# Differential attention and experts: attention's loop written out, with double-width exponentials in its last steps

### What does this kernel compute?

```python
def _L0_attn_ref(x, Wq, Wk, Wv, Wo, ...):        # x: (2, 2048, 256), 16 heads of 16
    Q1, Q2 = jnp.split(Q, 2, axis=-1)
    K1, K2 = jnp.split(K, 2, axis=-1)
    A1 = jnp.einsum('bhqd,bhkd->bhqk', Q1, K1) * scaling
    A2 = jnp.einsum('bhqd,bhkd->bhqk', Q2, K2) * scaling
    attn = jax.nn.softmax(A1, axis=-1) - lamb * jax.nn.softmax(A2, axis=-1)
    out = jnp.einsum('bhqk,bhkd->bhqd', attn, V)
    ...
x = _layernorm(x + _L0_attn_ref(x, ...), axis=-1)
x = _layernorm(x + _L0_ffn_ref(x, ...), axis=-1)  # top 2 of 8 experts, gelu
```

### Which lines change?

The loops over the 8 turns become Python loops on all engines, so all waits are on constants. Work of the turn that doesn't exist is no longer done: its first scores, reductions, maxima, loads of Q, K and copies of V. From step 1003 on (21 steps), the banks of the scores for the maxima are free; the transposed scores of two units go into one double bank there, and one exponential of 128x1024 takes both.

```diff
+    CHUNKS, STEPS = PAIRS * RC, PAIRS * RS
...
+    PAIRED = STEPS - AHEAD + LAG
...
-            with sp.Fori(0, HALFWAY) as it:
+            for it in range(HALFWAY):
                 pair(it)
...
-            with sp.Fori(HALFWAY, PAIRS) as it:
+            for it in range(HALFWAY, PAIRS):
                 pair(it)
...
-            with pool.Fori(0, PAIRS) as it:
+            for it in range(PAIRS):
...
+            def paired_scores(step, b):
+
+                c, p, kb = step // KB % CH, step // KB // CH % 2, step % KB
+                if step == PAIRED:
+                    pe.wait_ge(max_done[b], STEPS + 1)
+                else:
+                    pe.wait_ge(exp_done, UNITS * (step - 1) + 2 * (b + 1))
+                for h in range(2):
+                    r = slice(HALF * h, HALF * h + KM)
+                    mm = nc.tensor.matmul(scores[:, b, h, :], K[p][r, b, kb * P:(kb + 1) * P], Q[p][r, c, b, :],
+                                          start=True, stop=True)
+                mm.then_inc(scoresT_ready, 2)
+
+            def transposed(it, j, lc, b):
+                step = it * RS + j + LAG
+                if PAIRED <= step < STEPS:
+                    paired_scores(step, b)
+                elif step < PAIRED:
+                    for u in range(2 * b, 2 * b + 2):
+                        scores_of(it * 4 * RS, j + LAG, u, it * RC + lc)
...
-            with pe.Fori(0, PAIRS) as it:
+            for it in range(PAIRS):
...
                         weigh(j, 0)
-                        score_pair(item, ahead // KB, ahead % KB * 2)
-                        for u in range(2):
-                            scores_of(it * 4 * RS, j + LAG, u, it * RC + lc)
+                        if item < STEPS:
+                            score_pair(item, ahead // KB, ahead % KB * 2)
+                        transposed(it, j, lc, 0)
                         weigh(j, 1)
-                        score_pair(item, ahead // KB, ahead % KB * 2 + 1)
-                        for u in range(2, 4):
-                            scores_of(it * 4 * RS, j + LAG, u, it * RC + lc)
+                        if item < STEPS:
+                            score_pair(item, ahead // KB, ahead % KB * 2 + 1)
+                        transposed(it, j, lc, 1)
...
+            def paired_exps(step):
+                for b in range(2):
+                    i = UNITS * step + 2 * b
+                    act.wait_ge(scoresT_ready, i + 2)
+                    nc.scalar.activation(probs[:, i % RING:i % RING + 2, :], scores[:, b], ACT.Exp, scale=SCALE
+                                         ).then_inc(exp_done, 2)
...
-            with act.Fori(0, PAIRS) as it:
+            for it in range(PAIRS):
                 for j in range(RS):
 
-                    act.wait_ge(pv_done, it * RS + max(j, 1))
-                    exps(it * 4 * RS, j + LAG)
+                    if it * RS + j + LAG < STEPS:
+                        act.wait_ge(pv_done, it * RS + max(j, 1))
+                        if it * RS + j + LAG < PAIRED:
+                            exps(it * 4 * RS, j + LAG)
+                        else:
+                            paired_exps(it * RS + j + LAG)
...
-            with dve.Fori(0, PAIRS) as it:
+            for it in range(PAIRS):
...
-                        maxima(item, ahead // KB, ahead % KB, between)
+                        if item < STEPS:
+                            maxima(item, ahead // KB, ahead % KB, between)
+                        elif between is not None:
+                            between()
```

More of the change, by code:

```diff
@@ L543, in pair @@
                         store_att(lc - 1)
-                    if lc == CH:
-                        load_qk(0, (it * 2 + 2) % (NB * G))
+                    if lc == CH and it < PAIRS - 1:
+                        load_qk(0, it * 2 + 2)
                     if lc == CH + 2:
@@ L548, in pair @@
                                      w2.rearrange("e (c p) d -> e p c d", p=P)[it]).then_inc(w2_loaded, 16)
-                    load_max(it * RC + lc + 2, lc + 1)
+                    if it * RC + lc + 1 < CHUNKS:
+                        load_max(it * RC + lc + 2, lc + 1)
                 store_att(RC - 1)
             HALFWAY = PAIRS // NB
-            with sp.Fori(0, HALFWAY) as it:
+            for it in range(HALFWAY):
                 pair(it)
@@ L562, in _ @@
                 sp.wait_ge(att_stored[p], 16 * PAIRS * CH + 1)
-                sp.wait_ge(max_loaded[p], MXD * (PAIRS * CH + (p == 0)) + 1)
-            sp.wait_ge(qk_loaded[0], QKD * PAIRS)
+                sp.wait_ge(max_loaded[p], MXD * PAIRS * CH + 1)
+            sp.wait_ge(qk_loaded[0], QKD * (PAIRS - 1))
             sp.wait_ge(w2_loaded, 16 * E)
@@ L591, in _ @@
             cut_maxima(1, True)
-            with pool.Fori(0, PAIRS) as it:
+            for it in range(PAIRS):
                 for lc in range(RC):
-                    if lc % CH == 0:
+                    if lc % CH == 0 and 2 * it + lc // CH + 1 < 2 * PAIRS:
                         pool.wait_ge(pv_done, it * RS + lc * KB + 1)
@@ L599, in _ @@
                         else:
-                            copy_v(0, (it * 2 + 2) % (NB * G))
-                    cut_maxima(it * RC + lc + 2)
+                            copy_v(0, it * 2 + 2)
+                    if it * RC + lc + 1 < CHUNKS:
+                        cut_maxima(it * RC + lc + 2)
         @block.tensor
@@ L643, in _ @@
                             pe.wait_ge(qk_loaded[1], QKD * (it + 1))
-                        if ahead == 0:
+                        if ahead == 0 and item < STEPS:
                             pe.wait_ge(qk_loaded[0], QKD * (it + 1))
-                        if kb == KB - LAG:
+                        if kb == KB - LAG and it * RC + lc + 1 < CHUNKS:
                             pe.wait_ge(max_loaded[(lc + 1) % 2], MXD * (it * CH + (lc + 1) // 2 + 1) + 1)
@@ L734, in _ @@
                         between = None
-                        if kb == CUT:
+                        if kb == CUT and it * RC + lc + 1 < CHUNKS:
                             between = lambda: take_maxima(it * RS + (lc + 2) * KB, lc + 1)
-                        if kb == CUT + 1:
+                        if kb == CUT + 1 and it * RC + lc + 1 < CHUNKS:
                             between = lambda: turn_maxima(it * RC + lc + 2, lc + 1, MXD * (it * CH + (lc + 1) // 2))
-                        maxima(item, ahead // KB, ahead % KB, between)
+                        if item < STEPS:
+                            maxima(item, ahead // KB, ahead % KB, between)
+                        elif between is not None:
+                            between()
 class Chain:
```

### What did one profiled run look like?

The page is one execution under the profiler, slowest core; times in us unless marked ns, Lnnn a source line. Parts: engine busy times, 40 slices in busy tenths (PEclk is TensorE's granted clock), DMA queues, the critical chain, the costliest instruction groups (busy, mean ns, idle before and its releaser), DMA issues. The chain is left out here.

```text
span 3308.3 us, 84015 instructions
## 1 busy us (share of the span) xinstructions
PE 3118.6 (94%) x29391; PEld 1438.5 (43%) x29392; DVE 2792.1 (84%) x2955; ACT 2540.9 (77%) x4691; POOL 439.5 (13%) x637
## 2 busy tenths in 40 slices
PE   8989999999999999999999999999999867999995
PEld 4423333333333333233333333333333656999995
DVE  3599999999999999999999999999999884433433
ACT  3369998999999999899989998999999532333333
POOL 3000000000000000000000000000000343555554
PEclk9989999999999999999999999999999978999998
DMA  6620101101010102101010101011010661222224
GB/s 170 153 49 9 28 22 31 27 22 28 9 31 21 28 9 42 36 15 28 21 31 9 28 21 29 19 33 28 9 31 21 220 242 29 36 37 37 35 39 121
DMA packets 100989, 151.45 MB, mean 46 GB/s; under 512 B 21808, under 2 KB 66728, under 8 KB 98828
## 3 DMA queue, kind: packets, MB, share of 16 engines
q1 hardware_dynamic: 84684, 127.43, 15.3%
q0 software_dynamic: 15904, 18.66, 3.5%
HBM read 85.74 MB, written 60.30 MB: 44 GB/s over the span
## 5 line engine op out<-in xcount | busy, mean ns | idle before, releaser
L707 DVE TENSOR_REDUCE half_max<-scores 128x2 f32<-128x1024 f32 x2062 | 2349.9, 1216 | 48.5 <-PE scores L612 43.5
L681 ACT ACTIVATE probs<-bank 128x512 f32<-128x512 f32 x4104 | 2227.1, 595 | 147.9 <-PE bank L625 81.8
L661 PE MATMUL bank<-probs,V 128*32 128x256 f32 x16384 | 1319.8, 394 | 67.0 <-ACT probs L681 39.4
L612 PE MATMUL scores<-K,Q 48*128 48x512 f16 x4124 | 812.7, 391 | 9.8 <-DVE half_max L707 5.2
L625 PE MATMUL bank<-Q,K 50*128 50x512 f16 x4104 | 794.3, 381 | 0.0
L661 PEld LDWEIGHTS bank<-probs,V 128*32 128x32 f32 x16384 | 324.6, 108 | 627.1 <-issue 541.4
L612 PEld LDWEIGHTS scores<-K,Q 48*128 48x128 f16 x4124 | 198.4, 93 | 884.4 <-DVE half_max L707 704.6
L625 PEld LDWEIGHTS bank<-Q,K 50*128 50x128 f16 x4104 | 376.4, 94 | 118.7 <-ACT probs L681 3.6
L582 POOL TENSOR_SCALAR max_parts<-row_max 128x16 f16<-128x16 f32 x65 | 16.4, 252 | 2144.9 <-DVE row_max L713 2144.9
L1557 ACT ACTIVATE h<-u 128x1024 f32<-128x1024 f32 x71 | 75.0, 1056 | 262.3 <-DVE u L1601 262.3
L1520 PE MATMUL pre<-xgT,w 128*128 128x128 f32 x2272 | 267.3, 277 | 2.3 <-ACT xgT L1551 2.3
(11 more groups left out here) (188 smaller groups left out, 1128.7 us busy)
## 6 DMA issues: line engine op xcount, KB each, us to landing
attended<-att SPq DMA_DIRECT2D x64, 256.0 KB, 2.5
W<-in_L_ffn_w_dram SPq DMA_DIRECT2D x16, 1024.0 KB, 6.7
heads<-attended SPq DMA_DIRECT2D x7, 2048.0 KB, 9.3
Q<-q_parts SPq DMA_DIRECT2D x102, 128.0 KB, 5.4
K<-k_parts SPq DMA_DIRECT2D x102, 128.0 KB, 5.9
q_parts<-parts SPq DMA_DIRECT2D x64, 128.0 KB, 2.4
k_parts<-parts SPq DMA_DIRECT2D x64, 128.0 KB, 2.8
xs<-in_L_attn_x_dram SPq DMA_DIRECT2D x8, 512.0 KB, 4.4
```

Of the source, the lines that this page charges most:

```text
L612: mm = nc.tensor.matmul(scores[:, b, h, :], Q[p][r, c, up, t * P:(t + 1) * P], K[p][r, up, kc * TC:(kc + 1) * TC], start=True, stop=True)
L661: mm = nc.tensor.matmul(banks[att_bank[s // KB]][32 * u:32 * u + 32, q], V[wp][:, wk, u // 2, :], probs[:, 4 * s % RING + u, q], start=(wk ...
L681: nc.scalar.activation(probs[:, i % RING, :], banks[tile_bank[i]][:], ACT.Exp, scale=SCALE).then_inc(exp_done, 1)
L707: nc.vector.tensor_reduce(half_max[lc % 2][:, :, up, t, kc], scores[:, b], AX.X, ALU.max).then_inc(max_done[b], 1)
```

### How fast was the old version?

| what | before |
| --- | --- |
| median of 3 runs | 3309.89 us (3305.53 to 3311.95) |
| the profiled execution's own time | 3310.02 us |
| its span | 3308.3 us |
| PE busy | 3118.6 us (94%) |
| DVE busy | 2792.1 us (84%) |
| ACT busy | 2540.9 us (77%) |
| POOL busy | 439.5 us (13%) |
| mean granted TensorE clock | 0.973 |

### What was predicted before the run?

VectorE's reductions were taken to bound attention's step at 2.26 us; removing 40 us of loop edges and 10 us in the last steps gave 3310 - 40 - 10 = 3260 us, range 3250 to 3280.

### Did it help?

Run time went down by 1.6%.

| what | before | after |
| --- | --- | --- |
| median | 3310.92 us (4 runs, 3305.53 to 3318.92) | 3258.31 us (4 runs, 3255.12 to 3261.15) |
| ratio to before | | 0.9838, 95% interval 0.9824 to 0.9853 |
| the profiled execution's own time | 3310.02 us | 3255.12 us |
| its span | 3308.3 us | 3253.4 us |
| last copy of attention's output begins at | 2587.6 us | 2534.8 us |

Of the 54.9 us between the two spans, 52.8 us are there when attention ends.

A forecast was written before the change was run, and what follows sets the result against it.

The forecast's parts named there:

- the edges: Seven jumps between turns of attention's loop: cost 40 us of VectorE's idle time, nearly all expected back once written out.
- calm stretches: Attention away from the jumps: VectorE idles 0.09 us per 50 us, explaining about 4 of its 48.5 us idle.
- The way to slower that was named: Stalls come from fetching a long program, twice as often in straight code: 86 us against 50 saved, 3346 us; slower 0.04.
- The last 23 steps: Attention's end, without reductions and first scores for a turn that never comes: 10 us saved.
- Double exponentials: Exponentials of 1024 on ScalarE, bounding 21 of the last steps: 0.9 us each, 1.8 us a step, 9.7 us saved.
- The step before: Attention's step of four units, bound by two VectorE reductions at 1.13 us each: 2.26 us.
- The last two steps and the copies of the output: Attention's end: two steps with only weighing save 1.9 us; two copies of `att` on ScalarE's path take back 1.2.
- the lower clock in the tail: TensorE may be granted a lower clock in attention's last steps, giving back about 10 us.

The follow-up runs named there:

- pe_looped: The kernel before with every engine's loop written out but TensorE's: 3308.12 us, ratio 0.9996.
- two_a_turn: The kernel before, all loops kept, with two turns' code in each loop body: 3286.11 us, ratio 0.9926.
- pe_out: The kernel before with only TensorE's loop written out, the other engines keeping theirs: 3278.6 us, ratio 0.9907.

### Why was the prediction right?

The kernel before took 3310.9 us and the changed one 3258.3 us; 3260 us had been predicted, within 3250 to 3280.

**The main cause is that TensorE no longer jumps back at the end of a turn, seven times.** With all loops written out and nothing else changed the kernel took 3271.2 us against 3310.2: 39.0 of the 52.6 us. With TensorE's loop alone written out it took 3278.6 us (31.6 us of them), with all but TensorE's 3308.1 us, which can't be told from before. The prediction summed the edges (the jumps from one turn to the next) from VectorE's idle time before its reductions, 48.5 us less what calm stretches and the start explain, and put them at 40 us. That step was right in its mechanism and within 1 us; with all loops written out 9.7 us of that idle time were left, which makes the edges 38.8 us.

**What one edge consists of.** In the kernel before TensorE stood still for 3.7 to 4.5 us at each edge (27.6 us in seven pauses) with nothing to wait for but its own instructions. Behind that the granted clock was the lower one, 0.50 of full speed (from 1393.2 to 1402.5 us, behind the pause that ended at 1393.0): eight weighing matmuls took 1.08 us instead of 0.64, a pass of half a step took 1.98 us instead of 1.13, and each such pass cost VectorE 0.75 us of waiting. Inside the loop the low clock stands at the pauses alone: from 215 to 2587 us it was 0.50 in seven stretches of 3.4 to 10.2 us, each of which begins from 2.1 us ahead of a pause's end to 0.7 us behind it, and 1.00 between them; in the changed kernel, which has no such pause, it was 1.00 from 215 to 2488 us. What lowers it no run took apart. Together VectorE lost 4.6 to 7.2 us an edge, 39.9 us in all, of which 27.5 were the pauses and 12.4 the passes at the low clock.

**It is the jump that costs, not the work at the change of groups.** With the loops kept but two turns in each body, three edges instead of seven, the kernel took 3286.1 us against 3309.1, 5.8 us for each edge that went; at the changes of groups inside the body VectorE lost 0.17 us. The loads of Q and K and the copy of V happen there as before. The way to slower that was named, a stall in straight code (3346 us), didn't happen: in the calm stretches VectorE stayed busy 49.91 of 50 us, and from 215 to 2488 us TensorE never waited more than 0.4 us for its own instructions.

**What the prediction left out:** the other engines jump too. It put the stall down to TensorE's instructions and didn't ask what stands behind it. With only TensorE's loop written out, VectorE waits 9.0 us in seven pieces of 1.2 to 1.5 us for its own instructions, ScalarE has gaps of 1.5 to 2.0 us at the same places, and the kernel is 7.4 us slower than with all loops written out. Had the change written out one engine's loop only, the sum would have been wrong by that much; as it wrote out all of them, nothing was lost.

**The last 23 steps (the tail), which lose the reductions for a turn that doesn't exist, were put at 10 us and gave 12.9 by the medians** (3271.2 with all loops written out, 3258.3 for the whole change), and 11.0 between the first and last copy of attention's output in the profiled executions (2307.7 us and 2296.7 us). There each chunk of 16 steps used to take 36.6 us from copy to copy; the last two took 33.6 and 28.4 us, 11.2 us less together. Its terms:
- Double exponentials were put at 0.9 us each, 1.8 us a step, and have a pitch of 0.912 us, 1.82 us a step. The rows gave only the upper bound, 0.97; that the chosen 0.9 came so close is in part luck. The step before was put at 2.26 us, the pitch of the reductions alone, but was 36.6 / 16 = 2.287 us. So the 21 steps gave 21 x (2.287 - 1.824) = 9.7 us, as in the sum, with both of its factors off a little.
- More than half of the tail isn't the pairing's. With single exponentials and the work of the turn that doesn't exist left out, the kernel took 3264.0 us: the step fell to 2.02 us, since the reductions no longer bound it. That part gave 3271.2 - 3264.0 = 7.2 us, the pairing 5.7 by the medians and 3.2 inside attention in the profiled executions. The prediction gave no split.
- The last two steps and the copies of the output were put at 1.9 - 1.2 = 0.7 us and gave the rest, 1.5 us. The copies were put at 0.6 us each. The one between two chunks took 2507.82 - 2506.41 = 1.4 us from its start to the next exponential, as the first weighing of the new chunk waited for ScalarE and the next scores for that weighing: mis-sized by 0.8 us. The two last steps took 2.65 us, as two of 1.3 had it, but the first of them ran beside the last exponential, and the copy behind them stands at the end of attention in both kernels: neither should have been counted in full, and 0.8 us more came of these terms than the sum had.
- TensorE might have been granted the lower clock in the tail, with 10 us given back. It wasn't: the clock was 1.00 from 2494 to 2534 us, with TensorE busy 38.12 of 40 us.

What stays open is 2 us or so between what attention lost in the profiled executions and what the medians say: the runs of one kernel spread over 5 us and more, and the profiled executions differ by as much before attention begins.

### What carries over to other kernels?

Look at the edges of a hardware loop for idle time that an engine spends on "issue", and count what stands behind it, the lower clock above all: here 3.9 us of standing still cost 5.7 us, seven times. The price was for each jump, 5.6 to 5.8 us with a body of 128 steps and of 256, so two turns to a body was a cheap half-way (23 of 39 us here); write out the loop of the engine with the long stall first, then look again, as its stall hides shorter ones of the engines that wait for it (VectorE's 1.2 to 1.5 us here). Where a software pipeline runs ahead, cut off the work of turns that never come: it sat on the bounding engine here and cost 7 us.

### What did the runs show of the hardware?

- The jump back of TensorE's loop costs 3.3 to 4.5 us of standing still (17 pauses: seven in the kernel before, seven in pe_looped, three in two_a_turn), and VectorE's own 1.2 to 1.5 us (seven in pe_out). How much of that is the branch itself, no run shows.
- The pause has the shape of a wait for instructions. Queue q8 carries TensorE's: writing out TensorE's loop alone took it from 253 packets to 216, writing out all but TensorE's left it at 253. Its packets are of 16 KB (4.15 MB in 253). In each of the 17 pauses one packet of q8 starts 0.7 to 1.2 us behind the pause's start, takes 0.9 to 2.0 us, and TensorE resumes 1.6 to 1.8 us behind its end; the longest pause, 4.52 us, has the slowest packet, 2.02 us. In the changed kernel such packets come every 12.2 us (median) and take as long, 0.9 to 2.0 us, and no pause shows. The packets of q14, which fell from 148 to 87 when the other engines' loops were written out, are of 8 KB (1.21 MB in 148). That TensorE waits for that packet is read from the times alone; no run changed the fetch by itself.
- The looped engines here fetched more instructions than the same engines with straight code: before there were 253 packets on q8 and 148 on q14, with TensorE's loop alone written out 216 and 149, with all but TensorE's 253 and 87. How much of this is fetched again behind a jump, and how much is the loop's own instructions on registers, the counts don't tell.
- An exponential of 128x1024 from PSUM lasted 1.138 us against 0.595 us for 128x512, so the duration hardly shows a fixed cost that is saved (twice 0.595 is 1.190). The pitch does: 0.912 us against twice 0.505, 10% less. These back-to-back activations overlap, and the cost of one is read from the pitch of a busy stretch, not from its mean duration.
- How long the low clock lasted behind a pause varied: in the kernel before it was 0.50 from 1392.5 to 1402.7 us (10.2 us) and from 1095.5 to 1098.9 us (3.4 us), and VectorE waited another 0.75 us four times behind the pause near 1394 us and once behind the one near 1097 us, after waits of its own of 3.90 and 3.83 us. Edges with nearly the same pause so differ by over 2 us.
